# Cross-attention on eight cores: audio sums of squares and residual row as GpSimd sums over all partitions, output deviations on ScalarE

**Profiler page.** One profiled execution on the slowest core, in us unless ns is written; L12 is line 12 of the kernel. 1 busy time (PEld: TensorE's weight loads), 2 busy tenths in 40 slices (PEclk: granted clock), 3 DMA queues, 4 the chain that ended last, 5 costly groups with the idle time before them and its releaser, 6 DMA issues.

```text
span 139.1 us, 1552 instructions; the slowest of 8 cores (137.2 to 139.1 us)
## 1 busy us (share of the span) xinstructions
PE 130.4 (94%) x515; PEld 108.0 (78%) x515; DVE 93.5 (67%) x156; ACT 86.1 (62%) x173; POOL 41.6 (30%) x44
## 2 busy tenths in 40 slices
PE   7999999999999999999999899999999999999800
PEld 7988888878888887878888588888888988888700
DVE  0547966899996199996977569997322882134760
ACT  4579719999998592588753557774664604615510
POOL 2001000000000039600000049999691002957710
PEclk9999888888888888888888888888888888888886
DMA  3999999950000002990000592000011000030335
GB/s 117 199 278 328 317 222 325 356 208 0 0 0 0 0 0 38 243 393 9 0 0 0 33 264 84 0 0 0 0 75 75 0 0 5 0 151 0 131 100 70
DMA packets 6630, 13.99 MB, mean 101 GB/s; under 512 B 864, under 2 KB 1632, under 8 KB 6368
## 3 DMA queue, kind: packets, MB, share of 16 engines
q1 hardware_dynamic: 6480, 13.78, 34.2%
q10 hardware_dynamic: 144, 0.13, 0.4%
HBM read 11.81 MB, written 2.10 MB: 100 GB/s over the span
## 4 chain that ended last, share of the span: by engine, by line
PE 93%; DVE 1%; ACT 1%; issue 0%; DVEq 0%; POOL 0%; POOLq 0%
PE bank L256 36%; PE bank L282 14%; PE bank L424 12%; PE bank L301 9%; PE bank L348 7%; PE bank L441 3%; PE bank L331 3%; PE bank L371 3%; PE bank L491 2%; PE bank L402 1%; DVE xT_in L874 1%; PE bank L321 1%; PE bank L406 1%; PE bank L324 1%; PE bank L403 1%; PE bank L320 1%
## 5 line engine op out<-in xcount | busy, mean ns | idle before, releaser
L1040 POOL TENSOR_TENSOR res_parts_lo<-res_parts,res_parts_hi 128x512 fp32r<-128x512 f32 x1 | 1.3, 1291 | 39.7 <-ACT res_parts_hi L499 39.7
L1051 POOL TENSOR_TENSOR y<-y,res_parts 128x512 f32<-128x512 f32 x4 | 5.5, 1408 | 24.2 <-DVE res_parts L972 24.2
L561 ACT ACTIVATE probs<-bank,s_bias 128x512 f32<-128x512 f32 x8 | 5.5, 686 | 9.6 <-DVE s_bias L804 9.5
L802 DVE TENSOR_REDUCE s_max<-bank 128x1 f32<-128x512 f32 x8 | 5.5, 690 | 7.7 <-PE bank L256 7.6
L1040 POOL TENSOR_TENSOR c_lo<-c_in,c_hi 128x384 fp32r<-128x384 f32 x8 | 9.6, 1231 | 0.0
L740 DVE TENSOR_TENSOR cT_lo<-bank,cT_hi 128x512 fp32r<-128x512 f32 x6 | 4.1, 691 | 7.8 <-ACT cT_hi L499 7.8
L424 PE MATMUL bank<-wv_hi,cT_hi 128*128 128x512 f32 x21 | 9.2, 438 | 0.0
L424 PE MATMUL bank<-wv_hi,cT_lo 128*128 128x512 f32 x21 | 9.1, 434 | 0.0
L424 PE MATMUL bank<-wv_lo,cT_hi 128*128 128x512 f32 x21 | 9.1, 433 | 0.0
L256 PE MATMUL bank<-pT_lo,c_hi 128*128 128x512 f32 x20 | 8.7, 434 | 0.0
L256 PE MATMUL bank<-pT_hi,c_hi 128*128 128x512 f32 x20 | 8.7, 433 | 0.0
(11 more groups left out here) (172 smaller groups left out, 384.3 us busy)
## 6 DMA issues: line engine op xcount, KB each, us to landing
c_in<-in_ctx_rows SPq DMA_DIRECT2D x2, 768.0 KB, 7.7
y<-in_w_out SPq DMA_DIRECT2D x4, 256.0 KB, 7.8
q_raw<-in_w_text SPq DMA_DIRECT2D x4, 256.0 KB, 10.4
xT_in<-in_x_cols SPq DMA_DIRECT2D x4, 256.0 KB, 10.8
probs<-in_x_cols SPq DMA_DIRECT2D x4, 256.0 KB, 10.1
y<-in_x_rows SPq DMA_DIRECT2D x1, 1024.0 KB, 9.5
xT_in<-in_x_rows SPq DMA_DIRECT2D x1, 1024.0 KB, 11.5
out_rows<-y SPq DMA_DIRECT2D x4, 256.0 KB, 2.5
```

The lines of the kernel that those rows point to most:

```text
L561: nc.scalar.activation(probs[:, t, :], scores_bank[b][t][:, :], ACT.Exp, scale=SCALE, bias=s_bias[:, t:t + 1], accum_out=p_sum[:, t:t + 1] ...
L802: nc.vector.reduce_max(s_max[:, t:t + 1], scores_bank[b][t][:, :], AX.X).then_inc(s_smax, 1)
L1040: nc.gpsimd.tensor_tensor(lo, whole, f(hi), ALU.subtract).then_inc(made, 1)
L1051: nc.gpsimd.tensor_tensor(y[:, t, :], y[:, t, :], res_row[:, :], ALU.add).then_inc(s_xres, 1)
```

**Starting point.**

| | before |
|---|---|
| time, median of 3 runs (lowest to highest) | 141.12 us (140.67 to 141.16) |
| the profiled execution, its own time | 141.23 us |
| its span, the slowest core (all cores) | 139.1 us (137.2 to 139.1) |
| granted TensorE clock, mean of the cores | 0.817 to 0.824 |
| TensorE busy | 130.4 us, 94% of the span |
| VectorE busy | 93.5 us, 67% |
| ScalarE busy | 86.1 us, 62% |
| GpSimd busy | 41.6 us, 30% |
| HBM read and written | 11.81 MB and 2.10 MB |

**Reference program.**

```python
def layer_norm(x, gamma, beta):
    mu = jnp.mean(x, axis=-1, keepdims=True)
    var = jnp.mean(jnp.square(x - mu), axis=-1, keepdims=True)
    return (x - mu) * jax.lax.rsqrt(var + EPS) * gamma + beta
text_p = jnp.einsum('bld,dh->blh', H_l, W_text) + b_text      # (16, 512, 512)
audio_p = jnp.einsum('bsd,dh->bsh', H_a, W_audio) + b_audio   # H_a (16, 512, 384)
Q = layer_norm(text_p, g1, beta1)
K = layer_norm(audio_p, g2, beta2)
V = audio_p
scores = jnp.einsum('blh,bsh->bls', Q, K) / sqrt(512)
alpha = softmax(scores)
H_hyper = jnp.einsum('bls,bsh->blh', alpha, V)
H_hyper = jnp.einsum('blh,hk->blk', H_hyper, W_out) + b_out
return layer_norm(H_hyper + H_l, g_out, beta_out)
```

**Change tried.**

- `sum_squares(audio, b)` leaves TensorE; GpSimd's `partition_all_reduce` puts the same sums of both batches into SBUF (`audio.squares[:, 1, :]`), and ScalarE reads them there. The text sums stay on TensorE.
- `residual_row` (two matmuls over rounded parts) and its addition on VectorE go; GpSimd sums `res_parts` over the partitions and adds `b_out`. The DMA of `b_out` into `res_row` waits for `res_parts` now and no longer for its low part.
- GpSimd's order is: audio sum 0, residual sum, audio sum 1, context low parts 0, residual row, the additions to x of both batches.
- The output deviations are made by ScalarE with Ln and Exp, in place of a sum with EPS on VectorE and a power on GpSimd.
- ScalarE makes the fourth text high parts ahead of the first audio deviation.

```diff
--- before.py
+++ after.py
@@ -56,8 +56,7 @@
         res_parts = sb("res_parts", [P, H])
-        res_parts_hi, res_parts_lo = sb("res_parts_hi", [P, H], f32r), sb("res_parts_lo", [P, H], f32r)
-        ones_r = sb("ones_r", [P, P], f32r)
+        res_sum, res_row = sb("res_sum", [P, H]), sb("res_row", [P, H])
@@ -102,7 +101,7 @@
         cT1_in, xT1_in = probs[:, 0:KD, :], probs
-        res_row, go_row, be_row = res_parts, cT_in[:, 1, :], cT_in[:, 2, :]
+        go_row, be_row = cT_in[:, 1, :], cT_in[:, 2, :]
         qT_hi_of = ([qT_hi[:, c, :] for c in range(KH)],) * BATCHES
@@ -141,8 +140,7 @@
         s_wvmean = sem("wv_row_means")
-        s_resparts, s_resmm, s_res = sem("res_parts_made"), sem("res_product"), sem("res_row_made")
-        s_ones_r, s_resphi, s_resplo = sem("rounded_ones_made"), sem("res_parts_hi_made"), sem("res_parts_lo_made")
+        s_resparts, s_ressum, s_res = sem("res_parts_made"), sem("res_parts_summed"), sem("res_row_made")
@@ -217,7 +215,7 @@
             sp.dma_start(c_in[:, :, :], ctx_rows[0, :, :].rearrange("p (t d) -> p t d", t=T)).then_inc(s_c_in[0], DMA)
-            sp.wait_ge(s_resplo, 1)
+            sp.wait_ge(s_resparts, KH)
             sp.dma_start(res_row[:, :], b_out.rearrange("(a h) -> a h", a=1).partition_broadcast(P)).then_inc(s_b_row, DMA)
@@ -324,12 +322,12 @@
-            def sum_squares(side, b):
-
-                pe.wait_ge(side.biased, done(b, KH, KH - 1))
-                pe.wait_ge(side.added, done(b, KH - 1, KH - 2))
-                nc.tensor.matmul(side.stats[b][:, :], ones[:, :], side.squares[:, 0, :], start=True,
-                                 stop=True).then_inc(side.summed, 1)
+            def sum_text_squares(b):
+
+                pe.wait_ge(text.biased, done(b, KH, KH - 1))
+                pe.wait_ge(text.added, done(b, KH - 1, KH - 2))
+                nc.tensor.matmul(text.stats[b][:, :], ones[:, :], text.squares[:, 0, :], start=True,
+                                 stop=True).then_inc(text.summed, 1)
@@ -409,9 +407,7 @@
                 if 0 in ks:
-                    if b == 0 and t == 0:
-                        pe.wait_ge(s_res, 1)
-                    elif b == 0 and t == 3:
+                    if b == 0 and t == 3:
                         pe.wait_ge(text.normed, 2 * KH)
@@ -427,15 +423,6 @@
-            def residual_row():
-
-                pe.wait_ge(s_ones_r, 1)
-                pe.wait_ge(s_resphi, 1)
-                pe.wait_ge(s_exp, 1)
-                nc.tensor.matmul(R[0][:, :], ones_r[:, :], res_parts_hi[:, :], start=True, stop=False)
-                pe.wait_ge(s_resplo, 1)
-                nc.tensor.matmul(R[0][:, :], ones_r[:, :], res_parts_lo[:, :], start=False, stop=True).then_inc(s_resmm, 1)
-
             pe.wait_ge(s_ones, 1)
@@ -445,24 +432,21 @@
             wv_product(1)
-            sum_squares(audio, 0)
             wv_product(2)
...
             project_text1(1)
-            sum_squares(text, 0)
+            sum_text_squares(0)
             project_text1(2)
             project_text1(3)
-            sum_squares(audio, 1)
             for t in range(T):
...
                 transpose_probs0(t)
-            residual_row()
-            sum_squares(text, 1)
+            sum_text_squares(1)
             transpose_probs0(T - 1)
@@ -539,8 +523,9 @@
+                sums = audio.squares[:, 1, :] if side is audio else text.stats[b][:, :]
                 act.wait_ge(side.summed, done(b, 1, 0))
-                nc.scalar.activation(side.stats[b][:, :], side.stats[b][:, :], ACT.Ln, scale=1.0 / H,
+                nc.scalar.activation(side.stats[b][:, :], sums, ACT.Ln, scale=1.0 / H,
                                      bias=consts[:, EPSILON, 0:1]).then_inc(side.log_made, 1)
@@ -577,6 +562,15 @@
+            def inverse_deviation0(n):
+
+                t = slice(2 * n, 2 * n + 2)
+                act.wait_ge(s_ymv, 2 * n + 2)
+                nc.scalar.activation(y_var[:, t], y_mv[:, t, 1], ACT.Ln,
+                                     bias=consts[:, EPSILON, 0:1]).then_inc(s_yvar0, 1)
+                act.wait_ge(s_yvar0, n + 1)
+                nc.scalar.activation(y_rstd[:, t], y_var[:, t], ACT.Exp, scale=-0.5).then_inc(s_yrs0, 1)
+
             def norm_y0(t):
@@ -602,18 +596,25 @@
                 act.wait_ge(s_yssq1, t + 1)
-                nc.scalar.activation(y_var[:, t:t + 1], y_ssq[:, t:t + 1], ACT.Identity, scale=1.0 / H,
+                nc.scalar.activation(y_var[:, t:t + 1], y_ssq[:, t:t + 1], ACT.Ln, scale=1.0 / H,
                                      bias=consts[:, EPSILON, 0:1]).then_inc(s_yvar1, 1)
+                act.wait_ge(s_yvar1, t + 1)
+                nc.scalar.activation(y_rstd[:, t:t + 1], y_var[:, t:t + 1], ACT.Exp, scale=-0.5).then_inc(s_yrs1, 1)
...
                                      accum_out=y_ssq[:, t + n:t + n + 1]).then_inc(s_yssq_last, 1)
-                if n == 0:
-                    act.wait_ge(s_yssq_last, 1)
-                    nc.scalar.activation(y_var_half[:, :], y_ssq[:, t:t + 1], ACT.Identity, scale=1.0 / H,
-                                         bias=consts[:, EPSILON, 0:1]).then_inc(s_yvar_half, 1)
+
+            def inverse_deviation_last():
+                t = T - 1
+                act.wait_ge(s_yvar_half, 1)
+                act.wait_ge(s_yssq_last, 2)
+                nc.scalar.activation(y_var[:, t:t + 1], y_ssq[:, t + 1:t + 2], ACT.Ln, scale=1.0 / H,
+                                     bias=y_var_half[:, 0:1]).then_inc(s_yvar_last, 1)
+                act.wait_ge(s_yvar_last, 1)
+                nc.scalar.activation(y_rstd[:, t:t + 1], y_var[:, t:t + 1], ACT.Exp, scale=-0.5).then_inc(s_yrs1, 1)
@@ -634,8 +635,6 @@
             nc.scalar.preload_act_table_set("natural_log_exp_and_others")
-            act.wait_ge(s_ones, 1)
-            cut(ones_r[:, :], ones[:, :], s_ones_r)
             for c in range(KD):
@@ -655,8 +654,8 @@
             first_text_hi(2)
+            first_text_hi(3)
             inverse_deviation(audio, 0)
-            first_text_hi(3)
             wv_minus_means()
@@ -672,8 +671,6 @@
                 square(text, 0, c)
-            act.wait_ge(s_resparts, KH)
-            cut(res_parts_hi[:, :], res_parts[:, :], s_resphi)
             context_hi(0)
@@ -709,6 +706,7 @@
             centre_residual1(1)
+            inverse_deviation0(0)
             norm_y0(0)
@@ -718,6 +716,7 @@
                 probs_hi(1, j)
+            inverse_deviation0(1)
             probs_ctx_hi(1, 0)
@@ -728,6 +727,7 @@
             sum_squares_last(1, RIGHT)
+            inverse_deviation_last()
             act.wait_ge(s_yout_last, 2)
@@ -836,12 +836,6 @@
-            def var0(n):
-
-                t = slice(2 * n, 2 * n + 2)
-                dve.wait_ge(s_ymv, 2 * n + 2)
-                nc.vector.tensor_scalar(y_var[:, t], y_mv[:, t, 1], EPS, None, ALU.add).then_inc(s_yvar0, 1)
-
             def y_bias0(n):
@@ -861,14 +855,6 @@
-            def var_last():
-
-                t = T - 1
-                dve.wait_ge(s_yvar_half, 1)
-                dve.wait_ge(s_yssq_last, 2)
-                nc.vector.tensor_scalar(y_var[:, t:t + 1], y_ssq[:, t + 1:t + 2], 1.0 / H, y_var_half[:, 0:1], ALU.mult,
-                                        ALU.add).then_inc(s_yvar_last, 1)
-
             def finish1(t, columns, made):
@@ -876,6 +862,7 @@
             def finish1_whole(t):
+                dve.wait_ge(s_yg1, t + 1)
                 dve.wait_ge(s_yrs1, t + 1)
@@ -967,9 +954,6 @@
                 probs_lo(0, j)
-            dve.wait_ge(s_b_row, DMA)
-            dve.wait_ge(s_resmm, 1)
-            nc.vector.tensor_tensor(res_row[:, :], R[0][:, :], res_row[:, :], ALU.add).then_inc(s_res, 1)
             probs_ctx_lo(0, 0)
@@ -983,7 +967,6 @@
             score_max(1, 0)
-            var0(0)
             y_bias0(0)
@@ -991,7 +974,6 @@
             output_rows(0, 3)
-            var0(1)
             inverse_sums(1)
@@ -1007,7 +989,6 @@
             scale_last(1, RIGHT)
-            var_last()
             finish1_whole(2)
@@ -1035,6 +1016,11 @@
+            def sum_audio_squares(b):
+                pool.wait_ge(audio.added, done(b, KH - 1, KH - 2))
+                nc.gpsimd.partition_all_reduce(audio.squares[:, 1, :], audio.squares[:, 0, :], P,
+                                               bass.bass_isa.ReduceOp.add).then_inc(audio.summed, 1)
+
             def rest(lo, whole, hi, hi_made, hi_at, made):
@@ -1050,12 +1036,6 @@
-            def rstd0(n):
-
-                t = slice(2 * n, 2 * n + 2)
-                pool.wait_ge(s_yvar0, n + 1)
-                nc.gpsimd.tensor_tensor(y_rstd[:, t], y_var[:, t], consts[:, MINUS_HALF, t], ALU.pow).then_inc(s_yrs0, 1)
-
             def scale_shift0(t):
@@ -1063,36 +1043,30 @@
-            def rstd1(t):
-                if t < T - 1:
-                    pool.wait_ge(s_yvar1, t + 1)
-                else:
-                    pool.wait_ge(s_yvar_last, 1)
```

(25 more changed lines are left out.)

**After the run.** The edit saved 1.3% of the run time.

| | before | changed |
|---|---|---|
| time, median of the runs (lowest to highest) | 141.09 us (140.67 to 141.16, 4 runs) | 138.86 us (138.52 to 139.16, 4 runs) |
| ratio to before, 95% interval | | 0.9866 (0.983 to 0.9901) |
| span of the slowest core | 139.1 us | 136.6 us |
| granted TensorE clock, mean of the cores | 0.817 to 0.824 | 0.817 to 0.824 |
| TensorE, VectorE, ScalarE, GpSimd busy | 130.4, 93.5, 86.1, 41.6 us | 128.4, 94.6, 86.5, 47.7 us |

The account below looks back on a forecast made before the run. The prediction took TensorE to bound the kernel where the change acts: 141.1 us, less 2.6 us of removed TensorE work, plus 1.3 us lost again on VectorE, gives 139.8 us, with a range of 138.1 to 142.8.

Parts of the forecast that it names:

- the loss: VectorE before the last score maximum: operations slowed beside GpSimd, about 4 us less 2.7 us idle time, lose 1.3 us again.
- the end of the kernel: Output deviations on ScalarE: about as long as what they replace, so nothing was counted for them.
- TensorE's work counts: On TensorE's chain: removing two audio sums, 1.05 us each, and two residual-row matmuls takes 2.6 us off if nothing gives way.
- The residual row's two matmuls: On TensorE's chain: removing them was counted in full, 0.27 and 0.26 us.
- The price of a sum over all partitions: GpSimd, 512 columns: 3 to 5 us expected; TensorE would wait only above about 6 to 10 us.
- the audio norms: On VectorE: they now read their deviations from SBUF, so work on GpSimd can slow them too.
- GpSimd's gap: On GpSimd: context low parts and residual additions were to begin near 58 us; no idle time ahead of them was named.
- eleven operations: VectorE's stretch before the last score maximum: half of some eleven slowed by 0.7 us each, about 4 us.

**Why the prediction was right, and where its steps were off.**

The main cause of the gain: TensorE bounds the kernel, and 2.63 us of its work left it: two float32 sums at 1.05 us and two matmuls at 0.27 and 0.26 us. With the additions that slow VectorE held back, all of it came out: TensorE's last matmul ended 2.61 us earlier than before the change. The prediction was that this comes out as a gain, reduced by VectorE being slowed beside GpSimd, to 139.8 us, 1.3 us less than before; 138.86 us was measured, against 141.09 before, 2.2 us less. So the mechanism and the way were right. The gain was forecast too small, since the loss was sized at 1.3 us and came to 0.86, and since the end of the kernel was counted as nothing.

- **TensorE's work counts.** With the two audio sums made on TensorE again, unused, beside the changed kernel's own, the scores ended 2.1 us later and TensorE's last matmul 1.42 us later on the slowest core, 1.7 us on cores where GpSimd idled equally long. The time rose from a ratio of 0.9866 to 0.9954 of the kernel before, 1.2 us.
- **Part of the gain is given back at the last probabilities of the first batch.** The prediction took 1.3 us for this. Measured from the end of the audio projections, TensorE ended 107.30 us later before and 105.53 us later after the change: 1.77 us of the 2.63, so 0.86 us was given back on the slowest core (0.56 to 1.15 us over the eight cores). With GpSimd's residual additions held until VectorE had made its last audio low part, TensorE ended after 104.69 us, 2.61 us earlier than before the change, practically the whole of what was removed, and the time was 137.78 us. This is the shown cause of the loss: the additions, moved from 82 to 69 us, meet VectorE's operations with two tensors in SBUF, which took 1.6 and 1.3 us there on average instead of 0.7, and TensorE waits for the exponential behind them. That wait makes half of the loss on the slowest core, 0.43 us. The other half comes behind it: the last transposes stand in the chain with 0.37 us after the wait instead of 0.15, and the matmuls of the probabilities' low parts take 1.26 us instead of 1.05, because two more VectorE operations took 0.96 and 1.75 us ahead of those low parts. The Trainium skill, GPSIMD Engine Reference, Key points, says that GpSimd shares its SBUF interfaces with VectorE and contends with VectorE's instructions that have two SBUF inputs; the trace agrees, and operations with one of two tensors in PSUM kept 0.7 us beside it.
- **The residual row's two matmuls brought almost nothing by themselves.** With two matmuls of the same form put back in their place TensorE ended 0.13 us later on the core shown, and within 0.05 us of the changed kernel on cores where GpSimd idled equally long, not 0.53: it waits for the exponential there anyway. This is no further loss beside the 0.86 us but a part of it. The prediction counted the two matmuls in full and took the loss off as one term, which is sound: with the additions held back, so that TensorE does not wait there, their 0.53 us is part of the 2.61 us that came out.
- **The price of a sum over all partitions.** Expected at 3 to 5 us, it was 3.2 to 3.4 us for 128 x 512, and the first one ended at 30.8 us, ahead of ScalarE's reading at 33.15 us. Nothing waited for either audio sum; the second ended at 56.45 us, ahead of ScalarE's reading at 60.14 us. This step was right.
- **A step that was wrong: the audio norms.** The prediction said that they read their deviations from SBUF and could be slowed. ScalarE reads the sums from SBUF but writes Ln and Exp of them to the same PSUM bank as before; the norms took 0.7 us each beside GpSimd.
- **A step that was missed: GpSimd's gap.** The context low parts were expected near 58 us and came at 63.6, because GpSimd idled 7.1 us between its last sum and the next ordinary operation. The gap made the loss larger. It differs from core to core: where it was 6.82 us, VectorE's two additions of `q_squares` took 2.90 us together and TensorE ended 105.23 us after the audio projections; where it was 7.41 us they took 3.49 us and TensorE ended after 105.82 us, and the other six cores lie on the line between within 0.03 us. Each 0.1 us of gap cost 0.1 us, as GpSimd's later work then meets more of the first of these additions. The loss stayed under 1.3 us although eleven operations were counted and half of them expected slow; the four norms were not hit, which fits, but no run separates this.
- **The term left out: the end.** The output deviations on ScalarE were counted as nothing. From TensorE's last matmul to the end of VectorE's last operation it was 2.25 us with them and 2.58 us with the old form put back (2.58 before the change too), on every core: 0.33 us. It is not firm: in the kernel with the two sums made on TensorE again, which has ScalarE's deviations too, it was 2.53 us. The times could not tell this apart (138.74 us with the old form).

So 2.63 - 0.86 + 0.33 = 2.10 us by the traces of the slowest cores, and 2.23 us by the medians of the times.

**What to carry to other kernels.**

Before work goes from the bounding engine to another, ask what that work's new neighbours push along: here the sums cost TensorE nothing more, but the ordinary additions behind them slid into VectorE's tightest stretch and took back a third. A small matmul in front of a wait is nearly free, and taking it out gains nearly nothing until the wait is gone too. If GpSimd has both sums over all partitions and ordinary operations, order them so that the kind changes in its idle time.

**What the runs showed of the hardware.**

- GpSimd's sum over all partitions of a 128 x 512 float32 tile took 3.23 to 3.39 us; one of 128 x 2 took 0.40 to 0.91 us over the cores and kernels.
- Between such a sum and an ordinary GpSimd operation lay 7.1 and 6.95 us of idle time on the cores shown, 6.7 to 7.8 us over all cores, and 5.8 to 6.0 us the other way round; with the kinds changed in a stretch that was idle for other reasons the next operation started as its data came. The Trainium skill, GPSIMD Engine Reference, Instruction dispatch, puts the first call after newly loaded code at about 6 us; the gaps are near that size, and that they are such a load is not shown.
- With both tensors in SBUF, a VectorE operation of 128 x 512 took 0.96 to 1.77 us beside GpSimd's two-tensor operations in the changed kernel, 1.3 to 1.6 us on average, and in the kernel before once only 0.79 us; it took 0.7 us beside none or with one tensor in PSUM. GpSimd lost too: its four additions to the first batch's x took 6.60 us there, and 4.99 us when held until VectorE was done with such operations. Beside GpSimd's sums one text low part took 2.73 us (at 30.9 us, just after the second sum began) and others 0.7 to 0.9 us. Why that one took so long stays open.
- After 3.35 us without matmuls the granted clock was 0.50 (1.2 GHz) for the next five microseconds, after 1.00 (2.4 GHz) before.
